# Three products of rounded parts in place of one float32 product, for one layer's projection, queries and values

### What is the reference?

```python
xn = _layernorm(x, axis=-1)
x = x + _L1_gnn_ref(xn, edge_index, ...) + _L1_mix_ref(xn[None], L1_mix_W_qkv, ...)[0]
# in _L1_gnn_ref: two graph attentions; the first has 8 heads of 64
h = (x @ W1).reshape(n, H, C)                 # "gat1": 256x512 times 512x512
alpha_s = einsum('nhc,hc->nh', h, a_s)        # and alpha_d with a_d
logits = leaky_relu(alpha_s[src] + alpha_d[dst], 0.2)
alpha = segment_softmax(logits, dst, n)
out = segment_sum(h[src] * alpha[:, :, None], dst, n)      # then layer norm, elu, second attention
# in _L1_mix_ref: linear attention
q, k, v = split(x @ W_qkv, 3)                 # "q1", "k1", "v1": 256x512 times 512x512 each
q = softmax(q, over the 64 of a head); k = softmax(k, over the nodes)
out = (q (k^T v)) @ W_out + b_out
```

### What does the change do?

`gat1`, `q1` and `v1` are no longer one float32 product per chunk. With x = x_hi + x_lo and W = W_hi + W_lo, PE forms x_hi W_hi + x_hi W_lo + x_lo W_hi, three float32r matmuls of 128x512 per chunk into the same bank. The fourth product, of the two low parts, is left out. `k1` and all other products stay float32.

- ACT writes `xT_hi` (two copies of 128x512), directly after its part of `xT`; DVE writes `xT_lo` (two subtractions), directly after its part. The parts lie in memory that other tiles use at other times: `xT_hi` in that of `yT`, `xT_lo` in that of `ek`.
- ACT writes the high parts of the weights into `both_hi` and `both_lo` (`high`, eight slots of 128x512): `gat1` and `q1`, eight copies, behind the last `Relu` of layer 0's experts; `v1`, four copies, behind `hx_part(1)`, over the slots of `gat1`.
- DVE writes the low parts over the weight itself (`raw_r` is `raw` seen as float32r): `gat1` and `q1`, eight subtractions, ahead of the residual of layer 0's experts; `v1`, four subtractions, behind `al_slope` (L966 before) and ahead of `k_max(1, (0,))` and the subtraction that makes `mT_lo`.
- No DMA is added, removed or moved, and the order of PE's stages stays.

```diff
@@ buffers
+        with nc.sbuf_tensor("raw_r", [P, RAWS, UNIT], f32r) as raw_r:
+            pass
         raw = sb("raw", [P, RAWS, UNIT])
...
+            def low(self, c):
+                o = c * self.width
+                return raw_r[:, (self.first + o // UNIT) % RAWS, o % UNIT:o % UNIT + self.width]
...
+        high = [b[:, i, t * D:(t + 1) * D] for b in (both_hi, both_lo) for i in range(2) for t in range(T)]
@@ ACT
+            def weight_high(w, c, slot):
+                act.wait_ge(*arrived(w.unit(c)))
+                copy(high[slot], w.at(c)).then_inc(w_high, 1)
...
+            act.wait_ge(step_full, 6)
+            for c in range(C):
+                weight_high(Weight("gat1"), c, c)
+            for c in range(C):
+                weight_high(Weight("q1"), c, 4 + c)
             act.wait_ge(wa_full, 2)
             copy(wa[:, 3, 2 * H:A2], bank[7][:, 3 * A2 + 2 * H:4 * A2]).then_inc(wa_ready, 1)
             xT_part(2, 4)
+            for t in range(T):
+                act.wait_ge(xT_ready[t], 3)
+                copy(xT_hi[:, :, t * P:(t + 1) * P], xT[:, :, t * P:(t + 1) * P]).then_inc(xT_high, 1)
             alT_part(0, 6)
             hx_part(0)
...
             hx_part(1)
+            for c in range(C):
+                weight_high(Weight("v1"), c, c)
             act.wait_ge(mT_full, 1)
             copy(mT_hi[:, :], bank[2][0:2 * H, 0:N]).then_inc(mT_rounded, 1)
@@ DVE
+            def weight_low(w, c, slot, count):
+                dve.wait_ge(w_high, count)
+                V.tensor_tensor(w.low(c), w.at(c), high[slot].bitcast(f32), ALU.subtract).then_inc(w_low, 1)
...
             go(V.tensor_scalar(far[:, :, :], count[:, :, :], 0.0, -FAR, ALU.is_equal, ALU.mult))
+            for c in range(C):
+                weight_low(Weight("gat1"), c, c, 0 + c + 1)
+            for c in range(C):
+                weight_low(Weight("q1"), c, 4 + c, 4 + c + 1)
             dve.wait_ge(xT_full, 4)
...
+            for t in range(T):
+                cols = slice(t * P, (t + 1) * P)
+                dve.wait_ge(xT_ready[t], 3)
+                dve.wait_ge(xT_high, t + 1)
+                V.tensor_tensor(xT_lo[:, :, cols], xT[:, :, cols], xT_hi[:, :, cols].bitcast(f32), ALU.subtract)\
+                    .then_inc(xT_low, 1)
             alT_part(0, 6)
...
             go(V.tensor_scalar(al_slope[:, :, :], al[:, :, 0:H], SLOPE, None, ALU.mult))
+            for c in range(C):
+                weight_low(Weight("v1"), c, c, 8 + c + 1)
@@ PE
+            SPLIT = {"gat1": (0, 0), "q1": (4, 4), "v1": (0, 8)}
+
+            def rows_split(name, dst, t, chunks=range(C)):
+                w, (slot, count) = Weight(name), SPLIT[name]
+                cols = slice(t * P, (t + 1) * P)
+                pe.wait_ge(xT_low, t + 1)
+                for c in chunks:
+                    pe.wait_ge(w_low, count + c + 1)
+                    mm(dst, xT_hi[:, c, cols], high[slot + c], start=c == 0, stop=False)
+                    mm(dst, xT_hi[:, c, cols], w.low(c), start=False, stop=False)
+                    ins = mm(dst, xT_lo[:, c, cols], high[slot + c], start=False, stop=c == C - 1)
+                return ins
...
-            for c in (2, 3):
-                ins = mm(bank[2][:, :], xT_at(c, 0), gat1.at(c), start=False, stop=c == 3)
-            ins.then_inc(hx_full, 1)
-            rows_of("gat1", (2, 3), hx_full, 2, (1,))
+            rows_split("gat1", bank[2][:, :], 0, (2, 3)).then_inc(hx_full, 1)
+            rows_split("gat1", bank[3][:, :], 1).then_inc(hx_full, 1)
...
-            rows_of("v1", (5, 4), v_full, 2, (0,))
+            rows_split("v1", bank[5][:, :], 0).then_inc(v_full, 1)
```

More of the change, by code:

```diff
@@ L118, in gps_two_layers @@
         v = sb("v", [P, T, D])
+        with nc.sbuf_tensor("xT_lo", [P, C, N], f32r) as xT_lo:
+            pass
         ek = sb("ek", [P, T, D])
@@ L121, in gps_two_layers @@
         qT = ekT
+        with nc.sbuf_tensor("xT_hi", [P, C, N], f32r) as xT_hi:
+            pass
         yT = sb("yT", [P, C, N])
@@ L223, in gps_two_layers @@
         xn_less_one, sum_full = sem("xn_less_one"), sem("sum_full")
+        w_high, w_low = sem("w_high"), sem("w_low")
+        xT_high, xT_low = sem("xT_high"), sem("xT_low")
         dve_step, pool_step = sem("dve_step"), sem("pool_step")
@@ L1439, in _ @@
             node_rows(0, 6, 2)
[L1440 to L1443, removed]
+            rows_split("gat1", bank[2][:, :], 0, (0, 1))
             PAIR = (0, 1, 6, 7)
@@ L1481, in _ @@
             target_rows(2)
[L1482 to L1485, removed]
+            rows_split("q1", bank[2][:, :], 0, (0, 1))
             target_rows(3)
-            for c in (2, 3):
-                ins = mm(bank[2][:, :], xT_at(c, 0), q1.at(c), start=False, stop=c == 3)
-            ins.then_inc(q_full, 1)
+            rows_split("q1", bank[2][:, :], 0, (2, 3)).then_inc(q_full, 1)
             pe.wait_ge(hx_ready, 2)
-            rows_of("q1", (2, 3), q_full, 2, (1,))
+            rows_split("q1", bank[3][:, :], 1).then_inc(q_full, 1)
             pe.wait_ge(ekT_ready, 8)
-            rows_of("v1", (5, 4), v_full, 2, (0,))
+            rows_split("v1", bank[5][:, :], 0).then_inc(v_full, 1)
             AGG = ((0, 6), (1, 7))
@@ L1508, in _ @@
             aggregate(1)
-            rows_of("v1", (5, 4), v_full, 2, (1,))
+            rows_split("v1", bank[4][:, :], 1).then_inc(v_full, 1)
             pe.wait_ge(q_shifted, 4)
```

### What did one profiled run look like?

How to read it: one execution, slowest core, us unless ns; L and a number is a source line. 1 busy time by engine, 2 the same in 40 slices (tenths; PEclk the granted TensorE clock), 3 DMA queues, 4 the chain that set the end, 5 groups by cost and what they waited for, 6 DMA issues and landing times.

```text
span 215.4 us, 2895 instructions
## 1 busy us (share of the span) xinstructions
PE 208.3 (97%) x1010; PEld 140.4 (65%) x1010; DVE 142.5 (66%) x419; ACT 62.5 (29%) x148; POOL 21.0 (10%) x36
## 2 busy tenths in 40 slices
PE   6999999999999999999999999999998999999994
PEld 4785456667569989864466488449694464588741
DVE  3799999969899461340544718969982688946302
ACT  2713776224220111110010219961055303114200
POOL 3860010000111100000141000000110002110000
PEclk9999999999999999999999999999999999999999
DMA  6999799945050310047000000000008300000002
GB/s 171 350 390 362 232 418 411 410 164 195 2 182 18 116 78 0 3 120 269 0 0 3 0 0 2 0 3 0 0 0 252 141 0 0 0 2 3 0 0 97
DMA packets 8958, 23.65 MB, mean 110 GB/s; under 512 B 2409, under 2 KB 2409, under 8 KB 8945
## 3 DMA queue, kind: packets, MB, share of 16 engines
q1 hardware_dynamic: 8656, 23.42, 30.3%
q10 hardware_dynamic: 288, 0.07, 0.1%
HBM read 22.95 MB, written 0.52 MB: 109 GB/s over the span
## 4 chain that ended last, share of the span: by engine, by line
PE 82%; DVE 15%; issue 2%; POOL 0%; ACT 0%; POOLq 0%; DVEq 0%
PE bank L1179 14%; PE bank L1271 10%; PE bank L1283 10%; PE bank L1153 9%; PE bank L1228 6%; PE bank L1314 6%; PE bank L1190 3%; PE bank L1234 3%; DVE ring L784 3%; PE bank L1328 3%; PE bank L1235 2%; PE bank L1167 2%; DVE ring L787 2%; PE bank L1219 2%; DVE ring L985 1%
## 5 line engine op out<-in xcount | busy, mean ns | idle before, releaser
L1179 PE MATMUL bank<-raw,xT 128*128 128x512 f32 x88 | 39.3, 595 | 0.0
L1179 PEld LDWEIGHTS bank<-raw,xT 128*128 128x128 f32 x88 | 16.2, 190 | 18.3 <-issue 18.2
L301 POOL TENSOR_TENSOR rstd<-veps,minus_half 128x1 f32<-128x1 f32 x14 | 8.5, 609 | 153.7 <-DVE veps L561 130.9
L1271 PE MATMUL bank<-xT,raw 128*128 128x256 f32 x96 | 22.6, 385 | 0.0
L1314 PE MATMUL bank<-iota_bf 128*128 128x256 bf16 x134 | 19.9, 300 | 1.7 <-DVE iota_bf L760 1.7
L1283 PE MATMUL bank<-raw,ring 128*128 128x512 f32 x48 | 21.2, 594 | 0.0
L784 DVE TENSOR_SCALAR ring<-iota_bf,edges,radix 128x128 bf16<-128x128 bf16 x64 | 19.7, 367 | 0.0
L1271 PEld LDWEIGHTS bank<-xT,raw 128*128 128x128 f32 x96 | 17.6, 190 | 2.4
L1314 PEld LDWEIGHTS bank<-iota_bf 128*128 128x128 bf16 x134 | 14.4, 112 | 5.6 <-DVE iota_bf L760 1.7
L1283 PEld LDWEIGHTS bank<-raw,ring 128*128 128x128 f32 x48 | 9.0, 190 | 10.5 <-issue 10.4
L1190 PE MATMUL bank<-xT,raw 128*128 128x256 f32 x64 | 14.6, 382 | 0.2 <-issue 0.2
(11 more groups left out here) (259 smaller groups left out, 334.5 us busy)
## 6 DMA issues: line engine op xcount, KB each, us to landing
raw<-in_up SPq DMA_DIRECT2D x6, 512.0 KB, 9.1
raw<-in_down SPq DMA_DIRECT2D x6, 512.0 KB, 13.5
raw<-in_k SPq DMA_DIRECT2D x4, 512.0 KB, 5.8
raw<-in_q SPq DMA_DIRECT2D x4, 512.0 KB, 6.5
raw<-in_v SPq DMA_DIRECT2D x4, 512.0 KB, 7.5
raw<-in_out SPq DMA_DIRECT2D x4, 512.0 KB, 6.0
raw<-in_gat SPq DMA_DIRECT2D x4, 512.0 KB, 9.3
raw<-in_gnn SPq DMA_DIRECT2D x2, 512.0 KB, 10.8
```

The source lines that it names most:

```text
L1179: ins = mm(bank[banks[t]][:, :], xT_at(c, t), w.at(c), start=c == 0, stop=c == C - 1)
L1271: ins = mm(half(m // 2, m % 2), w.at(c, m * P, (m + 1) * P), xT_at(c), start=c == 0, stop=c == C - 1)
```

### How fast was the old version?

| | |
|---|---|
| median of 3 runs | 218.45 us |
| the 3 runs | 218.5, 216.74, 218.45 us |
| the profiled execution, device time | 217.09 us |
| its span, first to last instruction | 215.4 us |
| TensorE clock granted, mean | 1.000 |
| PE busy | 208.3 us, 97% of the span |
| DVE busy | 142.5 us, 66% |
| ACT busy | 62.5 us, 29% |
| POOL busy | 21.0 us, 10% |
| bytes moved by DMA | 23.65 MB, 110 GB/s mean |

### What was expected?

PE was taken to bound the kernel up to the end of `q1`, DVE after it. 217.09 - 3.1 gave 214.0, the median of 218.45 gave 215.35; the forecast was put between, 214.7, range 213.0 to 217.0.

### Faster or slower?

New time over old: 0.987, so faster.

| | before | with the change |
|---|---|---|
| median | 217.64 us (4 runs) | 214.69 us (4 runs) |
| lowest to highest | 216.74 to 218.5 us | 214.35 to 215.73 us |
| profiled execution, its span | 217.09, 215.4 us | 214.72, 212.9 us |

The ratio is 0.987, with a 95% interval of 0.983 to 0.992: faster by 1.3%.

A forecast was written before the change was run, and what follows sets the result against it.

The forecast's parts named there:

- What bounds: PE sets the time up to the end of `q1`, DVE the stage after; `v1` lies there and gains nothing.
- The prices: Per 128x512 chunk, float32 takes 0.86 us, three rounded products 0.70: gain 0.16 a chunk, 0.64 a tile.
- The smaller gain: On PE, each switch between float32 and rounded matmuls costs 0.19 us in either direction; rounded `q1` halves avoid it.
- steps 1 and 2: The first and second half of `gat1` tile 0 on PE: gain 0.51 us each.
- step 5's halves: The two halves of `q1` tile 0 on PE: gain 0.70 us for the first, 0.51 for the second.
- step 3: `gat1` tile 1 on PE: gain 0.45 us, after 0.19 for the switch to float32 `k1`.
- DVE as the next bound: At the second `qmax`: DVE's work moves only 1.47 us, PE's `q1` gain uses up its 1.64 us wait; 3.1 us earlier.
- The added work: Parts on ACT and DVE cost nothing: early ones end 2.1 us before the residual, `mT_lo` has 0.7 to spare.
- Behind `qmax`: DVE's chain after the second `qmax` stays unchanged, moving 3.1 us earlier; PE gets a hole of about 1.1 us before L1207.
- The late parts: Rival at `mT_lo`: slower ACT and DVE parts make PE wait, leaving a gain of 2.2 or 0.6 us; chance 0.14.
- The triples: Rival in `gat1` and `q1`: rounded products run slower than 0.2325 us each, leaving a gain of 0.3 us; chance 0.12.
- that rival: PE's clock falls to 1.2 GHz at the hole before L1207: 3.3 us lost or more, 218.0 to 221.3; chance 0.08.

The follow-up runs named there:

- The probe: The change plus unused test matmuls (float32r and float32 with 128 rows, float32r with 16) behind the last product: 0.19 us per row-count change, none for type.
- full rows: The change with all operands of 1, 2, 8 or 16 rows made 128 rows long, added rows zero: 211.76 us, ratio to before 0.976.
- late DVE: The change with four unused 128x512 subtractions on DVE between the last low part of `v1` and the first `kmax`: 219.13 us in one execution.

### Why the prediction came out as it did

The forecast was 214.7 us, and 214.69 was measured. That is closer than its steps deserve: the traced sum was 217.09 - 3.1 = 214.0, and 0.7 was put on for the higher runs of before; the gain was 2.6, and half a microsecond of the allowance covered for it. So the gain in the trace lies just under the 2.7 to 3.4 that the forecast itself stood for. The 2.95 us between the two medians is no better proof: two of before's four executions have the fall and one of the change's. The undisturbed means differ by 2.49.

1. **What bounds.** Right. `gat1` and `q1` pay, `v1` does not (two experiments, both signs).
2. **The prices.** Right in the main term: rounded products stand 0.23 us apart in the chain, tile 1 of `gat1` took 2.77 us and of `q1` 2.84, for 2.79 predicted. The Trainium skill's rule of four passes for true float32 ("FP8 and Floating Point Precision", TensorE Precision Notes) would have made it, as an estimate, 4 x 0.645 = 2.58; three rounded matmuls take 0.2 us a tile more than three quarters of the float32 product, as the rows of before did.
3. **The smaller gain: wrong, and the step that failed.** I read the 0.31 of a first broadcast and the 1.91 of a half tile as the price of going between float32 and float32r. The row shows a change of two things at once, type and row count, and I took the wrong one: the earlier trace rows has 128 rows float32 on the one side and 16 rows float32r on the other. The earlier trace rows also holds a row against my reading: the first half of `gat1` (L1443) takes 1.91 us with float32 matmuls of 128 rows ahead of it, so with no change of type. The probe gives 0.19 us for the row count and none for the type; the 0.19 of L1443 goes with the 16 weight columns of the products ahead, since it stays with full rows, and was not taken apart further. The change leaves every such place ahead of `k1` and around `q1` as it was (0.31 and 0.43 in the chain after). So steps 1 and 2, each half of `gat1` tile 0, gained 0.33 instead of 0.51; step 5's halves 0.33 and 0.34 instead of 0.70 and 0.51. In step 3 the same error had the other sign: the switch to `k1` costs nothing, and tile 1 gained 0.66 instead of 0.45. All of it is 16 chunks at 0.16 = 2.6 us, measured 2.64.
4. **DVE as the next bound: its arithmetic right, its condition not met.** `gat1` moved DVE's row by what PE gained, but with `q1`'s gain at 1.30 us instead of 1.87, PE still ended last: DVE waited 0.67 us and not 0. DVE also moved by more than the 1.47 of the prediction, by 2.64 - (1.64 - 0.67) = 1.67, which is 1.33 and the 0.33 of the first half of `q1`, ahead of `target_rows(3)`, to a hundredth.
5. **The added work.** Hidden as predicted: 2.9 us before the residual (2.1 predicted), last low part of `v1` at 125.96 (125.6), low part of `mT` ready 0.8 us ahead of PE (0.7). One size was off: the low parts of `xT` took 1.63 us as a pair (0.68 and 1.03), where two alike had 1.3, in a place that had room. An operation of POOL ran beside them; whether that is the cause no run shows.
6. **Behind `qmax`.** 18.74 us, unchanged, as predicted. The hole ahead of L1252 (L1207 before) was 1.46 us for 1.1. Two errors met: I had subtracted 0.57 for three switches that aren't there (all operands have 128 rows), and had counted PE 0.24 us ahead of DVE at `qmax`, where it was not. 0.17 + 2 x 0.64 gives 1.45.
7. **The rivals.** The late parts did not come; made late by 2.41 us, they cost what the spare time says. The triples ran at full pace. The clock did not fall behind the hole of 1.46 us (1.47 in its repeat) in the two profiles of the change; but it does fall in other places, below, and after a wait of 1.66 us it did once. So that rival was worth its chance, and 3.3 us was too high a price: the falls cost 1.5 us each. The factor was not what was off. I had it, 1.7, from idle turns where the profile's granted clock reads 1.00, so that row doesn't show it to be the clock's; the stretch at 0.50 with late DVE gives 3.44 / 1.92 = 1.8. It is the length: each fall seen lasts about 3.4 us, and I had let it last for all 8.0 us of that work.

### What carries over to other kernels?

A surcharge in a row has to be tied to one difference between its neighbours before it is used: here two differed, type and number of rows. A test of a few matmuls each told them apart, and a neighbouring row of the same trace, with the surcharge and no change of type, should have raised the doubt. On a path that PE sets, count how often its operands change between few and 128 rows, and give the small ones zero rows up to 128: a broadcast takes 0.12 us with 16 rows as with 128, four `memset`s are added, and it was worth 3.0 us of 217 here, more than splitting three products. Rounded triples pay 0.16 us per 128x512 chunk where PE sets the end, and nothing where it does not.

### What did the runs show that I had not expected?

**The number of rows.** A float32r matmul of 512 columns takes 0.2325 us with 16 rows as with 128; only the change costs, 0.19 us each way. The Trainium skill ("TensorE: Matmul & The Clock Gate", Step-by-step: what each phase is for) says that a weight load's time depends on its columns and not on its rows. The trace agrees: the loads of 128 columns in the probe take 0.18 us with 16 rows and 0.19 with 128. Why the change between them costs time these runs don't show.

**A fall of the clock in part of the executions.** Before had 216.7 and 218.5 us with little between, and a profile with the fall (the kernel with only `gat1`) shows what differs. One stretch of 1 us in before (columns as above):

```profile
118.00:119.00 1.00, 1.00 (x4) 0.52 (x4) 1.00 (x7) 0.00 (x0) 0.00 (x0) 1.00 0.00 0
```

The kernel with only `gat1`:

```profile
117.00:118.00 1.00, 1.00 (x8) 0.90 (x8) 1.00 (x7) 0.00 (x0) 0.00 (x0) 0.97 0.00 0
118.00:119.00 1.00, 1.00 (x4) 0.81 (x3) 1.00 (x7) 0.00 (x0) 0.00 (x0) 0.50 0.00 0
...
120.00:121.00 1.00, 1.00 (x4) 0.76 (x3) 1.00 (x7) 0.56 (x2) 0.00 (x0) 0.50 0.00 0
121.00:122.00 1.00, 1.00 (x5) 0.82 (x4) 0.90 (x7) 0.00 (x0) 0.00 (x0) 0.82 0.00 0
```

The granted clock is 1.2 GHz from 118 to about 121.4 us, with PE busy all the time there, and returns by itself; 218.47 - 216.94 = 1.5 us is what it costs. What decides it stays open. One gap on PE does not decide it alone: a wait of 1.66 us was followed by a fall in the kernel with late DVE, while holes of 1.46 (the change) and 1.74 us (full rows) at L1252 (its like in that kernel L1256) were not, and the fall at 118 us has no gap on PE in the 6 us ahead of it. In eleven profiles of kernels with 16-row matmuls it went with the first 30 idle turns of the program: 5.2 to 5.6 us long in the five with the fall, 5.9 to 6.3 in the six without. But the full-row kernels took 4.7 to 5.3 us for them in their three profiles and had no fall in 12 executions. Of the 14 of before beside those 3 had one, so that much luck is possible.
